# A fused two-layer decoder on eight cores: less filler around the mLSTM gates, broadcast products of 128 rows, and one signal for log-sigmoid

## The chip, the cores and the metric

The kernel runs on the eight cores of one Trainium2 chip (trn2), one batch element per core; the cores do not talk to each other. The time is the device time of the slowest core, in microseconds (us), and a run is one execution of the whole program. TensorE's clock has two levels in this trace, 2.4 GHz (granted clock 1.00) and 1.2 GHz (0.50), and each core's level changes on its own.

## The reference, cut to what matters

Two pre-norm decoder layers over a tensor of 8 x 256 x 128: a linear recurrence, cross attention with 16 heads and a distance bias, and a routed expert network; then linear attention, an mLSTM over the context, and a second routed expert network. The change lies in the mLSTM (batch b, 4 heads of 32, 256 steps):

```
ig, fg = gate_input @ ig_kernel + ig_bias, gate_input @ fg_kernel + fg_bias
log_D  = cumsum(log_sigmoid(fg))[s] - cumsum(log_sigmoid(fg))[t] + ig[t]    # t <= s
m      = max over t of log_D
C      = (q k^T / sqrt(32)) * exp(log_D - m)
h      = (C / max(|sum C|, exp(-m))) @ v, normalised per head, times a weight
x      = x + h
```

## The kernel before, in words

Each engine has its own instruction stream, written by hand, with semaphores between them. The streams are built by the same sequence (`course`, L414 to L427): eight slots of attention with recurrence, projection and the first expert network mixed in by due times, then, one behind another, `combine` (the first experts' results), `middle` (linear attention and the mLSTM), `tail` (the mLSTM's normalisation) and `second_moe` (the last expert network). Inside `middle` a `yield` with a number orders the pieces of one engine; nothing overlaps two of these last stages but what an engine has queued.

The mLSTM in `middle` goes in this order. TensorE makes the two gate rows for all 256 tokens (L1138, L1139; signal `gates_psum`), then the query-key products of the four heads (`qk`, L1143 and L1144). ScalarE takes |f|, exp(-|f|) and ln(1 + that) (L770 to L774), with a signal behind each. VectorE adds the input gate's bias (L1604), takes min(f, 0) (L1606), scans the forget gate into its cumulative sum (L1609), subtracts it (L1610), scans the running maximum `umax` (L1611; first `m_ready`) and adds the two (L1613; second `m_ready`). These six rows have 4 partitions, one for a head.

TensorE must spread `umax` of one head over 128 partitions. It does so by a product with `row[:, h]`, a matrix of 4 x 128 that is -1 in row h and 0 elsewhere (L1159, one product for a head, 4 rows deep). Between the second and third head it transposes `u36` (L1156), which VectorE copies into `uT` (L1616). ScalarE then makes the decay matrix of each head (L782, L783), GpSimd cuts its upper triangle (L614), VectorE multiplies with the query-key products (L1624), and TensorE weighs the values (`weigh_m`, L1165 to L1167). In `tail` VectorE works out the variance (to L1656, signal `hvar_ready`), GpSimd the inverse root (L620), and VectorE the new x and its layer norm (L1242 to L1254); `second_moe` begins when TensorE transposes that (L823) and takes routing (L1184) and the first up products (L1195).

Where TensorE would stand idle it runs filler, products of zeros with zeros into a bank that nobody reads (`keep_clock`, L813 to L818). One such product, as every product of 32-bit floats here, is two passes in the trace. There are 10 behind the query-key products (L1149), 3 behind the broadcasts (L1160), and 5 and 9 in `tail`, on both sides of a wait for `hvar_ready` (L1176 to L1178). TensorE takes its instructions in order, so what stands behind the filler waits until the filler is through.

Buffers are cleared once by GpSimd in `set_buffers` (L519 to L526), in slot 0. SyncE issues all loads; `row` comes behind the large `later_pack` (L488 and L489), after the second slot's attention operands.

Of the kernel before, what the change touches and what calls it, by code (L numbers as in the profile page):

```python
# [18 lines left out]
ACT = mybir.ActivationFunctionType  # L19
AX_X = mybir.AxisListType.X  # L20

P = 128
B, S, D = 8, 256, 128
# [10 lines left out]
MH, MD = 4, 32  # L34
# [74 lines left out]
def decoder(nc, a, out):  # L109
    with ExitStack() as ctx:  # L110
        def sb(name, shape, dt=F32):
            return ctx.enter_context(nc.sbuf_tensor(name, shape, dt))

        def sig(name, per):
            return Signal(nc, ctx, name, per)
# [3 lines left out]
        bank = [ctx.enter_context(nc.psum_tensor(f"bank{i}", [P, 512], F32)) for i in range(8)]  # L119
# [14 lines left out]
        att_pack, (w_x, b_xqk, center, w_route, wo_nat, bo_col, before, to_spot, from_spot, spot_head, spot_sum,  # L134
                   dscale, bv_row, bo_row) = packed("att_pack", ATT_PACK)
        later_pack, (earlier_and_ones, lower, pick, w_l, wg_raw, bg_l, b_up, gk_raw, onw) = packed("later_pack", LATER_PACK)
        row = sb("row", [MH, MH, P])
        b_rnn_half = sb("b_rnn_half", [P, 3 * EH])
        b_rnn_twice = sb("b_rnn_twice", [P, EH])
        bq_scaled = sb("bq_scaled", [P, 1])  # L140
# [14 lines left out]
        gbias = sb("gbias", [36, 1])  # L155
# [91 lines left out]
        ctxT = sb("ctxT", [P, S])  # L247
        ctx_tok = sb("ctx_tok", [P, NT, MH, MD + 1])
        rows = scratch(0, 8, S, rows=MH)
        ig, fsum, fmin, fabs, fln, fcum, umax, mrow = (rows[:, i] for i in range(8))  # L250
        u36 = sb("u36", [36, S])
        uT = sb("uT", [P, NT, 36])
        efm = sb("efm", [P, NT, MH])
# [20 lines left out]
        buffers_set = ctx.enter_context(nc.semaphore("buffers_set"))  # L274
# [85 lines left out]
        qs_ready = sig("qs_ready", HD // 2)  # L360
        lin_fold = sig("lin_fold", HD // 2)
        gates_psum = sig("gates_psum", 1)
        fabs_ready = sig("fabs_ready", 1)
        fexp_ready = sig("fexp_ready", 1)
        fln_ready = sig("fln_ready", 1)
        m_ready = sig("m_ready", 2)
        uT_psum = sig("uT_psum", 1)
        uT_ready = sig("uT_ready", 1)
# [2 lines left out]
        mb_psum = sig("mb_psum", MH)  # L371
# [55 lines left out]
            second_moe()  # L427

        RNN_LOADS, LOADS, LATER_LOADS = 1, 1, 5
        CONSTS, BUFFERS, PREPARED, LATER_OPS = 4, 6, 4, 8  # L430

        def setup_load(eng, dst, src, arrived):
            eng.dma_start(dst, src).then_inc(arrived, 16)
# [79 lines left out]
        def _(pool):  # L513
# [5 lines left out]
            def set_buffers():  # L519

                nc.gpsimd.memset(v_pad[:, :, :, 0, :], 0.0).then_inc(buffers_set, 1)
                nc.gpsimd.memset(v_pad[:, :, :, 1:, HD:HV], 1.0).then_inc(buffers_set, 1)
                nc.gpsimd.memset(v_pad[:, :, :, 1:, HV:], 0.0).then_inc(buffers_set, 1)
                nc.gpsimd.memset(ctx_tok[:, :, :, MD:MD + 1], 1.0).then_inc(buffers_set, 1)
                nc.gpsimd.memset(u36[:], 0.0).then_inc(buffers_set, 1)
                nc.gpsimd.memset(chosen[:], 0.0).then_inc(buffers_set, 1)  # L526

            def inverse_root(j, k):
# [99 lines left out]
        def _(act):  # L628
# [115 lines left out]
            def middle():  # L744
                k = 0
# [21 lines left out]
                turn_out(4, bank[7], k)  # L767
                yield 0.505
                act.wait_ge(gates_psum.sem, 1)
                nc.scalar.activation(fabs, bank[3][32:32 + MH, 0:S], ACT.Abs, bias=gbias[32:32 + MH, 0:1]).then_inc(fabs_ready.sem, 1)  # L770
                act.wait_ge(fabs_ready.sem, 1)
                nc.scalar.activation(fabs, fabs, ACT.Exp, scale=-1.0).then_inc(fexp_ready.sem, 1)
                act.wait_ge(fexp_ready.sem, fexp_ready.at(k, 1))
                nc.scalar.activation(fln, fabs, ACT.Ln, bias=1.0).then_inc(fln_ready.sem, 1)  # L774
                yield 0.55
                act.wait_ge(uT_ready.sem, uT_ready.at(k, 1))
                nc.scalar.activation(efm[:], uT[:, :, 32:32 + MH], ACT.Exp, scale=-1.0).then_inc(efm_ready.sem, 1)
# [29 lines left out]
        def _(pe):  # L807
# [3 lines left out]
            def half(n):  # L811
                return slice(n * S, (n + 1) * S)

            def keep_clock(products, idle=6):


                for _ in range(products):
                    nc.tensor.matmul(bank[idle][:, 0:S], idle_zeros[:, 0:P], idle_zeros[:], start=True, stop=True)  # L818
# [258 lines left out]
            def middle():  # L1077
                k = 0
# [67 lines left out]

                for h in range(MH):
                    qk(h)
                keep_clock(10)  # L1149
                yield 0.535  # L1150
                pe.wait_ge(buffers_set, BUFFERS)
                for h in range(MH):
                    if h == MH // 2:
                        pe.wait_ge(m_ready.sem, m_ready.at(k, 2))
                        for n in range(NT):
                            last = nc.tensor.transpose(bank[7][:, n * 36:(n + 1) * 36], u36[:, tok(n)], ident[0:36, 0:36])  # L1156
                        last.then_inc(uT_psum.sem, 1)
                    pe.wait_ge(m_ready.sem, m_ready.at(k, 1))
                    nc.tensor.matmul(bank[5 + h // 2][:, half(h % 2)], row[:, h], umax, start=True, stop=True).then_inc(mb_psum.sem, 1)  # L1159
                keep_clock(3, 3)  # L1160

                def weigh_m(h):
# [10 lines left out]

            def tail():
                yield 0.0
                keep_clock(5)  # L1176
                pe.wait_ge(hvar_ready.sem, 1)
                keep_clock(9)  # L1178

            def second_moe():  # L1180
                turn(5, bank[7], 0)
# [37 lines left out]
        def _(dve):  # L1219
# [335 lines left out]
            def middle():  # L1555
                k = 0
# [45 lines left out]
                yield 0.50  # L1602
                dve.wait_ge(gates_psum.sem, gates_psum.at(k, 1))
                nc.vector.tensor_scalar(ig, bank[3][0:MH, 0:S], gbias[0:MH, 0:1], None, ALU.add)  # L1604
                dve.wait_ge(fabs_ready.sem, 1)
                link(nc.vector.tensor_scalar(fmin, bank[3][32:32 + MH, 0:S], gbias[32:32 + MH, 0:1], 0.0, ALU.add, ALU.min))  # L1606
                yield 0.512
                dve.wait_ge(fln_ready.sem, fln_ready.at(k, 1))
                link(nc.vector.tensor_tensor_scan(fcum, fmin, fln, 0.0, ALU.add, ALU.subtract))  # L1609
                link(nc.vector.tensor_tensor(u36[0:MH, :], ig, fcum, ALU.subtract))  # L1610
                nc.vector.tensor_tensor_scan(umax, u36[0:MH, :], u36[0:MH, :], -BIG, ALU.max, ALU.max).then_inc(m_ready.sem, 1)  # L1611
# [77 lines left out]
def _layout(inp):  # L1689
# [27 lines left out]
    for h, (r, g, m) in enumerate(SPOT):  # L1717
        for d in range(HV):
# [4 lines left out]
                spot_head[spot, h] = 1  # L1723
            else:
                spot_sum[spot, h] = 1
    row = np.zeros((MH, MH, P), np.float32)
    for h in range(MH):
        row[h, h] = -1
    shared = {
# [58 lines left out]
```

## Time and profile before

| | |
|---|---|
| median of the 3 runs | 351.71 us (350.17 to 351.89) |
| the profiled execution | 350.84 us |
| span of its slowest core (core 6) | 349.1 us, 8391 instructions |
| outside the span | 1.7 us |
| busy, core 6 | TensorE 319.0 us (91%), ScalarE 241.4 (69%), VectorE 236.4 (68%), GpSimd 69.9 (20%) |
| mean granted clock | 0.941 (core 3) to 0.970 (cores 1 and 5) |

The spans of the eight cores run from their own first to their own last instruction; a time inside a core is counted from that core's first instruction. A busy share of TensorE says little here, since filler counts as busy. In the timeline's rows "x20" is a count of passes, and the brackets tell how long an engine stood idle before and what released it.

### The profile page before, as it was taken

The numbers are of one execution on the slowest core, as the hardware profiler recorded it, in microseconds if no ns is written. First come the engines' busy times: TensorE is split into PE (matmuls) and PEld (weight loads), VectorE is DVE, ScalarE is ACT, GpSimd is POOL, SyncE is SP. The second block draws the span as 40 slices with busy tenths as digits, with TensorE's granted clock in tenths as the row PEclk, the third lists the DMA queues.
The fourth block names the chain that finished last, engine by engine and source line by source line (L and its number), as shares of the span: only waits on it lengthen the run. The fifth ranks groups of instructions, "written<-read, shape, count | busy, mean of one in ns | idle before, by whom it ended". The sixth has DMA issues, their size and how long they took to land.

```text
span 349.1 us, 8391 instructions; the slowest of 8 cores (344.5 to 349.1 us)
## 1 busy us (share of the span) xinstructions
PE 319.0 (91%) x2825; PEld 256.4 (73%) x2825; DVE 236.4 (68%) x969; ACT 241.4 (69%) x558; POOL 69.9 (20%) x94
## 2 busy tenths in 40 slices
PE   6864598999999999999999999999988998998996
PEld 3653485787677877877877777788857786887996
DVE  4266468969989978989987987767637584344212
ACT  1573059999999899989989989988972321305451
POOL 4142231232350232214214113000000130120000
PEclk9988559999999999999999999999999999779999
DMA  7802606916717506704304304924040000000000
GB/s 179 276 26 76 155 5 159 291 49 165 186 45 166 142 3 153 171 27 124 74 3 126 74 3 116 242 82 123 0 122 3 0 0 2 0 0 2 1 3 15
DMA packets 26115, 29.57 MB, mean 85 GB/s; under 512 B 2764, under 2 KB 21460, under 8 KB 24792
## 3 DMA queue, kind: packets, MB, share of 16 engines
q1 hardware_dynamic: 26072, 29.03, 32.3%
q8 instruction: 23, 0.38, 0.5%
q14 instruction: 20, 0.16, 0.2%
HBM read 24.70 MB, written 4.33 MB: 83 GB/s over the span
## 4 chain that ended last, share of the span: by engine, by line
PE 66%; DVE 12%; ACT 8%; issue 7%; DMA 4%; POOL 1%; SPq 1%; DVEq 0%; ACTq 0%; POOLq 0%
PE bank L924 12%; PE bank L1009 8%; PE bank L946 8%; PE bank L844 6%; PE bank L905 6%; PE bank L818 6%; ACT prob L694 4%; PE bank L1195 4%; PE bank L1028 3%; DMA kr<-bounce_k 2%; PE bank L853 2%; PE bank L823 2%; DVE mix L1299 2%; ACT pT L681 1%; DVE n_rnn_xn L1254 1%
## 5 line engine op out<-in xcount | busy, mean ns | idle before, releaser
L694 ACT ACTIVATE prob<-mix,mneg 128x256 f32<-128x256 f32 x256 | 120.3, 512 | 7.5 <-DVE mneg L1403 7.2
L1403 DVE CUSTOM_DVE_ANT_0 mix<-bank,nb 128x256 f32<-128x256 f32 x256 | 97.2, 418 | 20.7 <-PE bank L905 14.9
L924 PE MATMUL bank<-rnn_pack,prob 128*128 128x128 f32 x512 | 81.2, 281 | 0.1
L681 ACT COPY pT<-bank 128x512 f32<-128x512 f32 x112 | 65.1, 581 | 4.9 <-PE bank L924 4.4
L924 PEld LDWEIGHTS bank<-rnn_pack,prob 128*128 128x128 f32 x512 | 57.5, 142 | 14.8 <-issue 11.8
L905 PE MATMUL bank<-kr,qr 72*128 72x256 bf16 x256 | 50.2, 279 | 2.2 <-DMA kr<-bounce_k 2.0
L946 PE MATMUL bank<-pT,v_pad 128*32 128x128 f32 x1024 | 41.2, 278 | 3.1 <-ACT pT L681 3.0
L946 PEld LDWEIGHTS bank<-pT,v_pad 128*32 128x32 f32 x1024 | 24.3, 109 | 18.7 <-issue 10.6
L818 PE MATMUL bank<-idle_zeros 128*128 128x256 f32 x124 | 34.1, 431 | 2.2 <-POOL phalf L517 1.3
L844 PE MATMUL bank<-n_rnn_xnT,rnn_pack 128*128 128x256 f32 x96 | 31.6, 440 | 1.8 <-ACT n_rnn_xnT L635 0.9
L905 PEld LDWEIGHTS bank<-kr,qr 72*128 72x128 bf16 x256 | 25.1, 101 | 9.8 <-DMA kr<-bounce_k 2.4
L1009 PE MATMUL bank<-w_down,hid 128*128 128x128 f32 x256 | 31.1, 275 | 0.0
L818 PEld LDWEIGHTS bank<-idle_zeros 128*128 128x128 f32 x124 | 25.9, 216 | 6.7 <-POOL phalf L517 1.3
L1009 PEld LDWEIGHTS bank<-w_down,hid 128*128 128x128 f32 x256 | 30.2, 192 | 0.4
L649 ACT ACTIVATE mix<-bank,b_rnn_half 128x256 f32<-128x256 f32 x48 | 21.0, 477 | 8.5 <-PE bank L844 8.3
L844 PEld LDWEIGHTS bank<-n_rnn_xnT,rnn_pack 128*128 128x128 f32 x96 | 18.4, 223 | 5.3 <-ACT mix L649 1.9
L800 ACT ACTIVATE hid<-bank,later_pack 128x256 f32<-128x256 f32 x32 | 13.1, 476 | 11.9 <-PE bank L1195 11.7
L1403 DVE DVE_READ_ACCUMULATOR2_ANT mneg<- 128x1 f32 x256 | 21.2, 83 | 0.0
L1681 DVE SCALAR_TENSOR_TENSOR x_e<-bank,gate,x_e 128x128 f32<-128x128 f32 x16 | 4.9, 345 | 20.2 <-PE bank L1009 20.2
L563 POOL TENSOR_TENSOR mix<-mix,qk_p 128x512 f32<-128x512 f32 x7 | 8.1, 1163 | 47.7 <-DVE qk_p L1351 47.7
L853 PE MATMUL bank<-rnn_pack,mix 128*128 128x128 f32 x64 | 9.9, 303 | 8.1 <-DVE mix L1310 8.1
L635 ACT COPY n_rnn_xnT<-bank 128x256 f32<-128x256 f32 x10 | 3.8, 380 | 19.5 <-PE bank L823 19.4
(247 smaller groups left out, 458.9 us busy)
## 6 DMA issues: line engine op xcount, KB each, us to landing
qr<-bounce_q SPq DMA_DIRECT2D x24, 192.0 KB
kr<-bounce_k SPq DMA_DIRECT2D x24, 192.0 KB
w_up<-in_w_up SPq DMA_DIRECT2D x8, 512.0 KB, 8.3
w_down<-in_w_down SPq DMA_DIRECT2D x8, 512.0 KB, 10.5
nb<-in_dist SPq DMA_DIRECT2D x8, 256.0 KB, 7.0
bounce_q<-qk_p SPq DMA_DIRECT2D x8, 192.0 KB, 2.1
bounce_k<-qk_p SPq DMA_DIRECT2D x8, 192.0 KB, 2.3
later_pack<-in_later_pack SPq DMA_DIRECT2D x1, 1028.5 KB
```

What stands on the lines that cost most here:

```text
L649: last = nc.scalar.activation(dst[:, e], gate_bank(k, g)[:, e * S:(e + 1) * S], ACT.Tanh, bias=b_rnn_half[:, g * EH + e:g * EH + e + 1], s ...
L681: nc.scalar.copy(pT[:, unit % PT_RING], bank[TURN + unit % 2][:]).then_inc(pT_act.sem, 1)
L694: last = nc.scalar.activation(prob[:, unit % PROB_RING, j], sc[:, unit % SC_RING, j], ACT.Exp, scale=-1.0, bias=mneg[:, k % 2, col:col + 1])
L818: nc.tensor.matmul(bank[idle][:, 0:S], idle_zeros[:, 0:P], idle_zeros[:], start=True, stop=True)
L844: last = nc.tensor.matmul(gate_bank(k, g)[:, half(e)], w_rnn[:, c * P:(c + 1) * P], n_rnn.xnT[:], start=True, stop=True)
L853: last = nc.tensor.matmul(bank[RNN][:, tok(n)], hT[:, e, tok(n)], wd_rnn[:, e], start=(e == 0), stop=(e == EH - 1))
L905: last = nc.tensor.matmul(bank[SCORE + unit % 2][:, half(j)], qr[:, k % 2, h, tok(qt)], kr[:, k % 2, h, :], start=True, stop=True)
L924: last = nc.tensor.transpose(bank[TURN + unit % 2][:, tok(NT * j + kt)], prob[:, unit % PROB_RING, j, tok(kt)], ident[:])
L946: last = nc.tensor.matmul(bank[VALUE][g * GROUP:(g + 1) * GROUP, to:to + P], window, pT[:, unit % PT_RING, tok(NT * j + kt)], start=first, ...
L1009: last = nc.tensor.matmul(to[:, tok(n)], hid[:, e % HID_RING, c, tok(n)], w_down[:, e, c], start=(c == 0), stop=(c == FC - 1))
L1195: last = nc.tensor.matmul(bank[2 * (e % 2) + c2][:, half(c)], w_up[:, e, f:f + P], n_moe.xnT[:], start=True, stop=True)
L1403: last = nc.vector.tensor_tensor_reduce(sc[:, unit % SC_RING, j], bank[SCORE + unit % 2][:, j * S:(j + 1) * S], nb[:, k, qt], 1.0, BIG, AL ...
```

## The change

The number of filler products behind the query-key products goes from 10 to 5, and in `tail` from 5 and 9 to 4 and 8. `row` becomes 128 x 128 for a head (the same four rows, and 124 rows of zeros), and the running maximum goes into a tile of its own with 128 partitions, `umax_t`, which GpSimd clears in `set_buffers`; the product of L1159 is then 128 rows deep, with the same result. The three signals between the steps of log-sigmoid become one, `forget_steps`, that counts to 3.

```
-        row = sb("row", [MH, MH, P])
+        row = sb("row", [P, MH, P])
+        umax_t = sb("umax_t", [P, S])
...
+        umax = umax_t[0:MH, :]
...
-        CONSTS, BUFFERS, PREPARED, LATER_OPS = 4, 6, 4, 8
+        CONSTS, BUFFERS, PREPARED, LATER_OPS = 4, 7, 4, 8
...
                 nc.gpsimd.memset(u36[:], 0.0).then_inc(buffers_set, 1)
+                nc.gpsimd.memset(umax_t[:], 0.0).then_inc(buffers_set, 1)
...
-                nc.scalar.activation(fabs, bank[3][32:32 + MH, 0:S], ACT.Abs, bias=gbias[32:32 + MH, 0:1]).then_inc(fabs_ready.sem, 1)
-                act.wait_ge(fabs_ready.sem, 1)
-                nc.scalar.activation(fabs, fabs, ACT.Exp, scale=-1.0).then_inc(fexp_ready.sem, 1)
-                act.wait_ge(fexp_ready.sem, fexp_ready.at(k, 1))
-                nc.scalar.activation(fln, fabs, ACT.Ln, bias=1.0).then_inc(fln_ready.sem, 1)
+                nc.scalar.activation(fabs, bank[3][32:32 + MH, 0:S], ACT.Abs, bias=gbias[32:32 + MH, 0:1]).then_inc(forget_steps.sem, 1)
+                act.wait_ge(forget_steps.sem, 1)
+                nc.scalar.activation(fabs, fabs, ACT.Exp, scale=-1.0).then_inc(forget_steps.sem, 1)
+                act.wait_ge(forget_steps.sem, 2)
+                nc.scalar.activation(fln, fabs, ACT.Ln, bias=1.0).then_inc(forget_steps.sem, 1)
...
                 for h in range(MH):
                     qk(h)
-                keep_clock(10)
+                keep_clock(5)
...
-                    nc.tensor.matmul(bank[5 + h // 2][:, half(h % 2)], row[:, h], umax, start=True, stop=True).then_inc(mb_psum.sem, 1)
+                    nc.tensor.matmul(bank[5 + h // 2][:, half(h % 2)], row[:, h], umax_t[:], start=True, stop=True).then_inc(mb_psum.sem, 1)
...
             def tail():
                 yield 0.0
-                keep_clock(5)
+                keep_clock(4)
                 pe.wait_ge(hvar_ready.sem, 1)
-                keep_clock(9)
+                keep_clock(8)
...
-                dve.wait_ge(fabs_ready.sem, 1)
+                dve.wait_ge(forget_steps.sem, 1)
...
-                dve.wait_ge(fln_ready.sem, fln_ready.at(k, 1))
+                dve.wait_ge(forget_steps.sem, 3)
...
-    row = np.zeros((MH, MH, P), np.float32)
+    row = np.zeros((P, MH, P), np.float32)
```

## Rows read from the trace of the kernel before

**Rows 1.** All cores: span in us, mean granted clock.
```profile
core 0: 348.3 us, clock 0.966
core 1: 345.8 us, clock 0.970
core 2: 346.7 us, clock 0.966
core 3: 348.6 us, clock 0.941
...
core 6: 349.1 us, clock 0.956
```

**Rows 2.** Chain that ended last, core 6, mLSTM: start, us, what.
```profile
290.14 0.04 issue
...
293.09 4.51 PE bank L818 x20
```

**Rows 3.** Timeline, core 6, from the gates to the decay.
```profile
294.86 0.68 DVE L1611 TENSOR_TENSOR_SCAN mix<-u 4x256 f32<-4x256 f32 x1
...
298.94 0.23 DVE L1616 COPY uT<-bank 128x72 f32<-128x72 f32 x1 [2.95 <-PE bank L1156]
```

**Rows 4.** Stretches of core 6 (start:end length, busy; third from the end PEclk).
```profile
293.02:297.53 4.51, 4.51 (x24) 3.71 (x20) 2.38 (x5) 0.55 (x2) 0.00 (x0) 1.00 0.00 0
297.53:300.44 2.91, 2.91 (x14) 2.03 (x14) 0.40 (x2) 1.21 (x5) 0.09 (x1) 1.00 0.00 0
300.44:303.85 3.41, 3.41 (x14) 3.05 (x13) 2.23 (x4) 1.61 (x6) 1.55 (x4) 0.50 0.00 0
```

**Rows 5.** Core 1: broadcast, weighing, tail, second experts (to their last up product).
```profile
297.61:301.55 3.94, 3.91 (x18) 2.58 (x17) 0.97 (x4) 2.25 (x8) 0.82 (x2) 1.00 0.00 0
301.55:304.25 2.70, 2.70 (x25) 2.70 (x25) 1.66 (x3) 0.56 (x2) 0.81 (x2) 1.00 0.00 0
304.25:312.98 8.73, 7.19 (x36) 5.88 (x36) 4.34 (x18) 0.37 (x1) 2.45 (x2) 1.00 0.00 0
312.98:339.01 26.03, 25.52 (x167) 23.39 (x167) 7.05 (x27) 13.36 (x32) 0.00 (x0) 1.00 0.01 2
```

**Rows 6.** Core 6, the same four stretches.
```profile
297.53:302.10 4.57, 4.57 (x17) 3.34 (x17) 1.52 (x5) 2.81 (x9) 1.23 (x3) 0.82 0.00 0
302.10:307.09 4.99, 4.99 (x26) 4.98 (x24) 1.11 (x2) 0.00 (x0) 0.41 (x1) 0.50 0.00 0
307.09:316.29 9.20, 8.74 (x35) 7.22 (x36) 4.34 (x18) 0.37 (x1) 2.45 (x2) 0.80 0.00 0
316.29:342.32 26.03, 25.53 (x167) 23.39 (x167) 7.05 (x27) 13.38 (x32) 0.00 (x0) 1.00 0.01 2
```

**Rows 7.** The first stretch of core 2, and the fourth of core 0.
```profile
297.20:302.32 5.12, 5.12 (x17) 3.71 (x17) 2.08 (x5) 2.81 (x9) 1.64 (x4) 0.72 0.00 0
...
313.73:341.45 27.72, 27.21 (x168) 24.56 (x167) 7.05 (x27) 13.68 (x32) 0.00 (x0) 0.94 0.01 2
```

**Rows 8.** Passes of the broadcast and of the filler by their lines: ns min/median/max.
```profile
L1159 PE MATMUL bank<-mix,row x8: 374/374/478, 297.5 to 299.6; 4*128 4x256 f32 x8
...
L818 PE MATMUL bank<-idle_zeros x124: 379/379/795, 1.3 to 314.8; 128*128 128x256 f32 x124
```

**Rows 9.** Timeline, core 1, the end of tail.
```profile
304.25 6.29 PE L818 MATMUL bank<-idle_zeros 128*128 128x256 f32 x28
...
311.61 0.44 PE L823 MATMUL bank<-rnn_pack,n_moe_xn 128*128 128x128 f32 x2 [1.08 <-DVE n_moe_xn L1254]
```

**Rows 10.** Setup on core 6: GpSimd, SyncE's issue of `row`, two stretches.
```profile
12.14 0.62 POOL L542 TENSOR_SCALAR mix<-mix 128x512 f32<-128x512 f32 x1 [4.46 <-ACT mix L649]
...
60.08 0.43 SPq L433 DMA_DIRECT2D row<-in_row  x1
...
60.00:64.00 4.00, 4.00 (x56) 3.13 (x57) 3.39 (x20) 3.58 (x9) 0.00 (x0) 1.00 0.97 195
...
72.00:76.00 4.00, 4.00 (x40) 2.96 (x39) 2.37 (x11) 3.85 (x11) 1.16 (x1) 1.00 0.02 7
```

More of the change, by code:

```diff
@@ L249, in decoder @@
         rows = scratch(0, 8, S, rows=MH)
-        ig, fsum, fmin, fabs, fln, fcum, umax, mrow = (rows[:, i] for i in range(8))
+        ig, fsum, fmin, fabs, fln, fcum, _, _ = (rows[:, i] for i in range(8))
+        umax = umax_t[0:MH, :]
         u36 = sb("u36", [36, S])
@@ L362, in decoder @@
         gates_psum = sig("gates_psum", 1)
-        fabs_ready = sig("fabs_ready", 1)
-        fexp_ready = sig("fexp_ready", 1)
-        fln_ready = sig("fln_ready", 1)
+        forget_steps = sig("forget_steps", 1)
         m_ready = sig("m_ready", 2)
```

## The prediction, made before the changed kernel was run

> **What bounds the kernel now.** I read the spans of the cores first, since the slowest one is the metric [rows 1]: core 6 sets the end with 349.1 us, the profiled execution took 350.84, so 1.7 us lie outside the span. Cores 6 and 3 also have the two lowest mean clocks. Then the chain that ended last, from the gates on [rows 2]: behind the query-key products it runs through 20 passes of filler, 4.51 us, and only then through the first broadcast. So in the stage that the change touches, TensorE's own filler ends last. What it hides stands in the timeline [rows 3]: the scan of the running maximum, the last thing that the broadcast needs, is over at 294.86 + 0.68 = 295.54, while the first broadcast starts at 297.53 [rows 6]. TensorE could have begun 2 us before. What follows waits for TensorE alone: VectorE stood idle for 2.95 us before it copied `uT` [rows 3].
>
> The third view is the clock, and it has to be read core by core. On core 6 it is 1.00 during the filler and the broadcasts, and falls to 0.50 at 300.44, right behind a stretch that held the eight passes of 4 rows, two small transposes and little else [rows 4]. Core 1 kept 1.00 through all four stretches from the first broadcast to the last up product: 3.94 + 2.70 + 8.73 + 26.03 = 41.40 us [rows 5]. Core 6 needed 4.57 + 4.99 + 9.20 + 26.03 = 44.79 [rows 6]; the weighing, 24 passes, took 4.99 at half clock against 2.70. The loss is 3.39 us. Core 2 lost 5.12 - 3.94 = 1.18, say 1.2, in the first stretch [rows 7]. Core 0 kept its clock up to the second experts and lost there: 27.72 against 26.03, 1.69 us [rows 7]. The three cores left out of [rows 1] and core 3 repeat these patterns: 3 that of core 6, 7 that of core 2, 4 that of core 0, 5 that of core 1. Without these losses the ends would be: core 0 348.3 - 1.7 = 346.6, core 1 345.8, core 6 349.1 - 3.4 = 345.7, core 2 346.7 - 1.2 = 345.5, core 3 348.6 - 3.4 = 345.2; core 5 goes with core 1, cores 4 and 7 lie lower. So six cores are within 1.4 us of each other, and which of them loses clock decides the time.
>
> **The change, part by part.** *Five filler products fewer behind the query-key products.* Ten passes of 4.51/20 = 0.2255 us are 2.26 us [rows 2]; the filler would end at 293.09 + 2.26 = 295.35. Next late is VectorE's running maximum at 295.54; with a handover of 0.04 to 0.05, as from VectorE to the transposes before [rows 2], the broadcast starts at 295.60 in place of 297.53. That is 1.93 us earlier, on every core. The second `m_ready` is one small VectorE operation later and is needed only behind two heads of broadcasts. Everything behind it (copy, decay, cut, product, weighing, tail) moves along, since it waited for TensorE. Bounds: 1.7 if the handover is slow, 2.0 if it costs nothing. The cover that is gone: any delay on ScalarE or VectorE in log-sigmoid is now paid one for one.
>
> *Broadcasts of 128 rows.* A pass with 4 rows has a median of 374 ns, one of the filler with 128 rows 379 [rows 8]: 5 ns each over 8 passes, 0 to 0.04 us; I take 0. What it may give is clock. During the filler, which is 128 rows deep, core 6 held 1.00 for 4.51 us; behind the 4-row stretch it fell [rows 4]. If the deeper passes count like filler, the fall at this place goes: 3.39 us back on cores 3 and 6, 1.2 on cores 2 and 7, nothing on the other four. Bounds 0 and all of that; I take all, because the filler is the nearest row: same width, same depth, also mostly zeros.
>
> *Tail: 5 and 9 products become 4 and 8.* At full clock 28 passes of filler took 6.29 us, and TensorE still stood bare for 1.08 before the transposes [rows 9]. Four passes fewer, 4 x 6.29/28 = 0.9 us, make that about 2.0 bare. The filler is not on the path there, so nothing is gained on a core at full clock. On cores 3 and 6 the filler ran slowly and covered all of it, up to a delay below 0.5 us; with their clock back they come to this gap too. It is where cores 0 and 4 lost 1.69 us in the second experts [rows 7], 2 of the 6 that came with a bare stretch of about 1.1. With 2.0, I estimate that half to two thirds of all eight lose it. Bounds for one core: 0, and 3.39 if the clock stays down longer, as it did on core 6 [rows 6].
>
> *Setup.* The new clear of 128 x 256 is one more small operation, and GpSimd stood idle for 4.46 us before its next work behind the clears [rows 10], which hides it. Cost 0; if that cover were gone at most 0.6 us, as the operation of 128 x 512 there. `row` grows from 8 to 256 KB. At the 195 GB/s of its neighbourhood the 248 KB more are 1.3 us of transfer; the queue was nearly empty from 72 on [rows 10], ahead of the next slot's operands, and `row` is needed at 295. SyncE's issue takes 0.43 us now [rows 10]; it waits for nothing in a hurry behind it. I take 0 for both, with 1.3 as the upper bound.
>
> *One signal for three.* The same waits at the same places; 0, within 0.1 either way.
>
> **The sum.** Every core's clean end moves by -1.93: core 0 to 344.7, core 1 to 343.9, core 6 to 343.8, core 2 to 343.6, core 3 to 343.3. With one loss of 1.69 these are 346.4, 345.6, 345.5, 345.3, 345.0; with the long loss of 3.39 they are 348.1 to 346.7. With six cores near the top and a loss on most, the slowest lies between 346.4 and 347.3; I take 346.9. With 1.7 outside that is 348.6, 2.2 less than the profiled execution. The median of the three runs lies 0.87 above that execution, and 351.71 - 2.2 would be 349.5. Between both I say 349.1.
>
> **A rule against it.** The Trainium skill, page "Perfetto Trace Analysis", section "Matmul Optimizations", says that TensorE's power follows its utilization, so that products should come back to back in batches; by that rule, taking filler out in two places gives clock away, and the sum would be that of the long loss or of the last case below. The trace agrees for the tail, where bare stretches precede the falls on cores 0 and 4; for the filler ahead of the broadcasts no row decides, since only about 0.25 us become bare there.
>
> **The rivals.**
> - *Forecast (chance 0.50):* the fall behind the broadcasts goes, single losses in the tail set the end: 348.4 to 349.9, 349.1.
> - *Clean (0.12):* no late core loses in the tail. Core 0 ends at 344.7, and 346.4 to 347.3 with what lies outside. For: the clock held on four of six cores with 1.1 us bare. Against: the bare stretch nearly doubles.
> - *Long loss (0.27):* on a core near the top the clock falls in the tail and stays down well into the second experts, 3.39 us. 348.1 + 1.7 = 349.8, up to 350.7 with the 0.87 of the median: little to tell from before. For: core 6 stayed down for three of its stretches; a bare stretch ahead of the second experts leaves little that could raise it.
> - *The broadcasts don't help (0.05):* the deeper passes leave the clock as it was, core 6 keeps its 3.39, and only the 1.93 come: 350.84 - 1.93 = 348.9, up to 349.8 by the median.
> - *Slower (0.06):* with less filler the clock falls already in the mLSTM and, over the longer bare stretch, does not come back before the second experts. It decides if a core of the top three is down from the weighing to the first up products: 346.6 - 1.93 + 3.39 + 2 x 1.69 = 351.4, 353.1 with the outside and 354.0 with the 0.87. Against: three 128-row batches (5 products, the broadcasts, 3 products) stand between.
>
> **How the numbers follow.** A measurement of this kernel tells about 0.5% from no change, 1.8 us: faster means below 349.95, slower above 353.5. The forecast (nearly all of it), the clean case and half of the case without help are faster, 0.61; the long loss, the rest and part of the last case are the same, 0.34; slower 0.05. The range takes in the clean case at its upper end, the bounds of the shift, and the long loss with the transfer's bound in part: 347.3 to 351.0. No case of the other sign holds much, so no second range is needed.
>
> **What would show it.** Right: the first broadcast starts within 0.1 us of the end of the running maximum's scan, and the filler before it ends earlier; the weighing takes 2.7 us on all cores, with 1.00 granted; the bare stretch before the last transposes is near 2 us; more than two cores have 27.7 us or more for the second experts. Wrong: a core still at 0.50 in the weighing (the broadcasts), fewer cores falling in the second experts than before (the tail), slot 2 of the attention starting later (the load of `row`), or a broadcast that waits for anything but the running maximum.

## The result, and the profile after

The changed kernel takes 349.71 us, the kernel before 351.45 us (medians of 12 runs each, on one chip), which is 1.7 us less. The ratio of the two is 0.9946, with a 95% interval of 0.9931 to 0.9962: 0.54% faster. That lies just beyond the 0.5% that the prediction set as the bound, and the interval reaches to both sides of it. The profiled execution took 349.72 us, its span is 348.0, so 1.7 us lie outside as before.

The view of the cores (span, mean granted clock) answers to [rows 1]:

```profile
core 0: 344.9 us, clock 0.970
core 1: 343.8 us, clock 0.960
core 2: 348.0 us, clock 0.966
core 3: 345.3 us, clock 0.975
...
core 6: 345.3 us, clock 0.956
core 7: 345.8 us, clock 0.955
```

Seven cores end by 345.8, and one, core 2, ends 2.2 us later and alone makes the time. Before, three cores stood within 0.8 us at the top. The chain that ended last (start, us, what), in the same place as [rows 2]:

```profile
295.78 0.69 DVE umax_t L1612
296.60 1.10 PE bank L1160 x4
...
300.53 0.41 PE bank L1166 x2
```

The 20 passes of filler are gone from the chain. It now runs through VectorE's scan of the running maximum and from there straight to the broadcast. (All lines behind the new clear are one higher than before.) The timeline of core 2 (start, us, engine, line, what; in brackets the idle time ahead of it and who ended that) says the same, and answers to [rows 3] and [rows 9]:

```profile
293.94 2.42 PE L819 MATMUL bank<-idle_zeros 128*128 128x256 f32 x10
...
295.78 0.68 DVE L1612 TENSOR_TENSOR_SCAN umax_t<-u 4x256 f32<-4x256 f32 x1
...
296.60 1.10 PE L1160 MATMUL bank<-umax_t,row 128*128 128x256 f32 x4 [0.24 <-DVE umax_t L1612]
...
297.98 0.23 DVE L1617 COPY uT<-bank 128x72 f32<-128x72 f32 x1 [1.07 <-PE bank L1157]
...
303.23 5.73 PE L819 MATMUL bank<-idle_zeros 128*128 128x256 f32 x24
310.60 0.44 PE L824 MATMUL bank<-rnn_pack,n_moe_xn 128*128 128x128 f32 x2 [1.64 <-DVE n_moe_xn L1255]
```

The filler ends at 296.36, the scan at 296.46, and the broadcast starts 0.14 behind the scan. VectorE's idle time ahead of `uT` fell from 2.95 to 1.07. In the last two rows stands what the change took from the tail: TensorE is bare for 1.64 us before the last transposes, against 1.08 on a core at full clock before [rows 9].

The windows of core 2 and of core 1 in the four stretches of [rows 5, 6] (start:end, length, then busy time of PE, PEld, DVE, ACT and POOL; third from the end the granted clock). Core 2:

```profile
296.60:300.53 3.93, 3.70 (x17) 2.67 (x17) 1.29 (x5) 2.26 (x8) 0.83 (x2) 1.00 0.00 0
300.53:303.23 2.70, 2.70 (x25) 2.70 (x25) 1.66 (x3) 0.56 (x2) 0.82 (x2) 1.00 0.00 0
303.23:312.37 9.14, 7.00 (x33) 5.45 (x32) 4.34 (x18) 0.37 (x1) 2.45 (x2) 0.94 0.00 0
312.37:341.20 28.83, 28.33 (x167) 25.35 (x168) 7.06 (x27) 13.71 (x32) 0.00 (x0) 0.90 0.01 2
```

Core 1, in the same profiled execution:

```profile
295.61:299.54 3.93, 3.70 (x17) 2.67 (x17) 1.29 (x5) 2.25 (x8) 0.82 (x2) 1.00 0.00 0
299.54:302.24 2.70, 2.70 (x25) 2.70 (x25) 1.66 (x3) 0.56 (x2) 0.81 (x2) 1.00 0.00 0
302.24:310.97 8.73, 8.02 (x33) 6.30 (x32) 4.34 (x18) 0.37 (x1) 2.44 (x2) 0.80 0.00 0
310.97:336.99 26.02, 25.52 (x167) 23.38 (x167) 7.06 (x27) 13.37 (x32) 0.00 (x0) 1.00 0.01 2
```

The broadcasts and the weighing take 3.93 and 2.70 on both, at 1.00; all eight cores agree to 0.02. The 4.99 of core 6 before is nowhere to be found. Core 1 goes through the four stretches in 41.38 us; core 2 needs 44.60, and its 3.22 of loss lie wholly behind the bare stretch: the clock is at half from 311.23, between the transposes and the routing, to 318.05, well into the second experts. Core 0 loses the smaller sum there, as a core did before [rows 7]:

```profile
310.36:338.08 27.72, 27.21 (x168) 24.54 (x168) 7.06 (x27) 13.68 (x32) 0.00 (x0) 0.94 0.01 2
```

The stretches at half clock of the two, core 2 first and then core 0:

```profile
311.23:318.05 6.82, 6.55 (x17) 5.40 (x18) 2.56 (x13) 3.57 (x8) 0.00 (x0) 0.50 0.00 0
311.00:314.41 3.41, 3.41 (x10) 2.67 (x9) 2.17 (x11) 3.17 (x6) 0.00 (x0) 0.50 0.00 0
```

Core 2's begins 0.63 us behind the start of the last transposes (310.60) and lasts 6.8 us; core 0's begins 2.00 us behind theirs (309.00) and lasts 3.4. The two sizes of loss, 3.2 and 1.69 us, go with these two lengths.

**Where the time went.** From the start of the last gate pass to the first broadcast core 6 before took 5.70 us (291.83 to 297.53); core 2 now takes 3.86 (292.74 to 296.60): 1.84 less, as on every core. The slowest core's stretch fell from 44.79 to 44.60. Its last gate pass began 0.91 later, which the runs could not tie to the change (below). Together 0.91 - 1.84 - 0.19 = -1.12, and that is 350.84 to 349.72. So the shift came whole, and of the clock that came back in the weighing nearly all was lost again behind the tail. Medians here are taken over all executions of a kernel and ratios over those in which no die ran long at a lower clock, and in the profiled execution of e3b cores 2 and 3 were held at a lower clock and are left out of its counts.

### The profile page after: what moved, and what is told of

Read it like the earlier page. It is cut to its first block, busy times and chain, and to the rows that moved or that the text cites. A ratio compares the mean times of both kernels' runs of the same rounds, so it can differ in the third digit from the quotient of the medians.

```text
span 348.0 us, 8364 instructions; the slowest of 8 cores (343.5 to 348.0 us)
## 1 busy us (share of the span) xinstructions
PE 314.1 (90%) x2811; PEld 251.5 (72%) x2811; DVE 236.7 (68%) x969; ACT 241.7 (69%) x558; POOL 70.1 (20%) x95
## 4 chain that ended last, share of the span: by engine, by line
PE 62%; DVE 13%; ACT 9%; issue 8%; DMA 4%; POOL 2%; SPq 1%; DVEq 0%; POOLq 0%; ACTq 0%
PE bank L925 12%; PE bank L1010 8%; PE bank L947 8%; PE bank L906 6%; PE bank L845 6%; PE bank L1196 5%; ACT prob L695 4%; PE bank L1029 3%; DMA kr<-bounce_k 2%; PE bank L854 2%; PE bank L824 2%; DVE mix L1300 2%; ACT pT L682 2%; DVE mix L1306 1%; DVE mix L1404 1%
## 5 line engine op out<-in xcount | busy, mean ns | idle before, releaser
L819 PE MATMUL bank<-idle_zeros 128*128 128x256 f32 x110 | 28.6, 409 | 2.3 <-POOL phalf L517 1.3
L819 PEld LDWEIGHTS bank<-idle_zeros 128*128 128x128 f32 x110 | 21.7, 204 | 5.9 <-POOL phalf L517 1.3
L1196 PE MATMUL bank<-n_moe_xnT,w_up 128*128 128x256 f32 x64 | 17.9, 433 | 0.0
```

The lines of the kernel that those rows point to most:

```text
L1196: last = nc.tensor.matmul(bank[2 * (e % 2) + c2][:, half(c)], w_up[:, e, f:f + P], n_moe.xnT[:], start=True, stop=True)
```

## The experiments

They ask three things: which part of the gain belongs to the shorter filler and which to the deeper broadcasts; whether the tail's missing filler costs what the two give; and whether the new losses can be had out. In each profile the same two things are counted: cores whose clock falls in the broadcasts or the weighing, and cores that lose 1.7 us or more behind the tail's filler, nearly all of it in the second experts. Numbers in the table are products of filler (two passes each).

| kernel | filler behind the query-key products | rows of the broadcasts | filler in the tail | median us | ratio to before [95%] | cores that lose in the second experts |
|---|---|---|---|---|---|---|
| before | 10 | 4 | 5, 9 | 351.45 | 1 | 2 of 8 |
| changed | 5 | 128 | 4, 8 | 349.71 | 0.9946 [0.9931, 0.9962] | 12 of 24 (three profiles) |
| e1 | 5 | 4 | 5, 9 | 350.59 | 0.9963 [0.9929, 0.9996] | 0 of 8 |
| e2 | 10 | 128 | 5, 9 | 350.09 | 0.9967 [0.9949, 0.9985] | 4 of 8 |
| e3 | 5 | 128 | 5, 9 | 347.49 | 0.9885 [0.9856, 0.9914] | 1 of 8 |
| e3b, the same | 5 | 128 | 5, 9 | 348.05 | 0.9921 [0.9884, 0.9957] | 3 of 6 |
| e4 | 5 | 128 | 4, 8, 2 | 347.32 | 0.9906 [0.9870, 0.9941] | 0 of 8 |
| e4b, the same | 5 | 128 | 4, 8, 2 | 346.96 | 0.9892 [0.9849, 0.9934] | 0 of 8 |
| e5 | 5 | 128 | 2, 4 | 349.84 | 0.9957 [0.9942, 0.9973] | 8 of 8 |
| e6 | 0 | 128 | 5, 9 | 349.18 | 0.9924 [0.9902, 0.9946] | 3 of 8 |
| e7 | 5 | 128 | 5, 9, 2 | 347.92 | 0.9905 [0.9874, 0.9935] | 0 of 8 |
| e8 | 10 | 4 | 4, 8 | 352.44 | 1.0025 [0.9999, 1.0052] | 6 of 8 |

Kernels e1 to e4 ran on one chip; e3b, e5, e6 and a control on a second; e4b, e7, e8 and a control on a third. The medians are of 6 runs for e3, e4b, e5 and e6 and of 12 for the others, and each ratio is to the kernel before on the same chip, so from one chip to another the ratios are to be compared. All compute the whole reference.

**e1: the shorter filler alone**, on the kernel before.

```
-                keep_clock(10)
+                keep_clock(5)
```

> The kernel before with one edit: 5 filler products behind the query-key products in place of 10; the broadcasts stay 4 rows deep and the tail keeps 5 and 9 products. Theory (the wait for filler and the clock are two separate gains): the first broadcast comes 1.85 us after the last gate pass's start plus 2.0 as in the changed kernel (3.86 us from the start of the last gate pass, 5.70 before), on all cores, but with less work of full depth around the shallow broadcasts the granted clock falls to 0.50 from the weighing on, on three or more cores, 3.4 us or more each; the time is about as before, 350.0 to 351.5. Rival (the filler is the whole gain, the depth of the broadcasts does nothing): the time equals the changed kernel's, 349.7, and no more cores are low in the weighing than in the changed kernel (none).

The first broadcast came 3.86 us behind the start of the last gate pass, as in the changed kernel, with four rows and three signals. So the shift belongs to the filler, and neither the deeper broadcasts nor the single signal takes part in it. The clock did not do what was expected: one core of eight fell in the weighing, not three or more. But that one sets the end. Core 7 (from the first broadcast to its second experts; columns as above):

```profile
296.26:300.18 3.92, 3.92 (x17) 2.56 (x17) 1.28 (x5) 2.25 (x8) 0.82 (x2) 0.95 0.00 0
300.18:305.18 5.00, 5.00 (x25) 5.00 (x24) 1.66 (x3) 0.56 (x2) 0.81 (x2) 0.50 0.00 0
305.18:315.09 9.91, 9.45 (x37) 7.78 (x36) 4.34 (x18) 0.37 (x1) 2.44 (x2) 0.75 0.00 0
```

It loses 3.48 us and ends at 347.9, with the next core at 345.2. The gain of 1.84 is there on every core, and one core's clock takes more than that. In time alone e1 and the changed kernel cannot be told apart (0.9963 and 0.9946, with intervals that overlap), so the rival, that the shorter filler is the whole gain, is not settled here but by e3.

**e2: the deeper broadcasts alone** (the changed kernel with the three old counts).

```
-                keep_clock(5)
+                keep_clock(10)
...
-                keep_clock(4)
+                keep_clock(5)
...
-                keep_clock(8)
+                keep_clock(9)
```

> The changed kernel with its filler as before (10 behind the query-key products, 5 and 9 in the tail): only the broadcasts of 128 rows, the clear, the larger load and the one signal remain of the change. Theory: weighing at 1.00 on all eight cores, 2.7 us; the first broadcast at 5.70 us from the start of the last gate pass as before; gain by the clock alone, 0.4 to 1.0 us against before, 350.5 to 351.0. Rival (depth does nothing to the clock): about one core in two is low somewhere between the broadcasts and the end of the weighing, and the time is that of before, 351.5. Rival (the load of row or the clear costs): slower than before by up to 1.3.

The first broadcast came 5.62 us behind the last gate pass (292.18 to 297.80), where it was 5.70 before: next to nothing. No core was at half clock through the weighing; core 7 came nearest, with 2.89 in place of 2.70, as its clock fell 0.4 us before the end. Four cores lost 1.69 in the second experts. The time, 350.09, is a little better than the 350.5 to 351.0 that was expected. Core 0, the weighing and the second experts:

```profile
301.64:304.35 2.71, 2.71 (x25) 2.71 (x25) 1.67 (x3) 0.57 (x2) 0.81 (x2) 1.00 0.00 0
...
313.08:340.80 27.72, 27.22 (x168) 24.57 (x168) 7.06 (x27) 13.64 (x32) 0.00 (x0) 0.94 0.01 2
```

With ten products of filler in both, one core of eight fell here, and that at the very end, where 7 of 16 fell with four rows (before, e8). So the depth does bring the clock back in the weighing, and cores then fall one stage later, as the prediction said of cores that come to the tail's gap at full clock.

**e3 and e3b: both, with the tail's filler kept.**

```
-                keep_clock(4)
+                keep_clock(5)
...
-                keep_clock(8)
+                keep_clock(9)
```

> The changed kernel with 5 and 9 filler products in the tail in place of 4 and 8. Theory of the prediction (the shorter tail filler costs clock): TensorE is bare for 1.1 us before the last transposes on a core at full clock, fewer cores fall in the second experts, no long loss; 0.3 to 0.8 us faster than the changed kernel, 349.0 to 349.4. Rival (on cores whose clock falls behind the weighing, filler at 0.50 sets the end of the tail, and the cut is there for them): on those cores the last transposes wait for filler, 0.3 to 0.7 us later than in the changed kernel, and the time is the same or up to 0.5 slower, 349.7 to 350.2.

> The changed kernel with 5 and 9 filler products in the tail again, now beside the changed kernel on the same chip. Theory (the cut in the tail costs clock on the slowest core): 1.0 to 2.2 us faster than the changed kernel, 347.3 to 348.7. Rival (the difference seen before was one of chips): within 0.5 us of the changed kernel.

On the chip of e1 and e2 the two parts together give 4.0 us (0.9885), more than the 1.3 and 1.2 of each alone, and more than was expected: 347.49 in place of 349.0 to 349.4. In the profiles each part alone leaves cores at half clock, one in the weighing (e1) or four in the second experts (e2). One core in eight lost 1.70 in e3. The interval of e3 (0.9856 to 0.9914) lies wholly below that of e1 (0.9929 to 0.9996), so with the short filler the depth is worth time. On the second chip the gain is smaller, 2.8 us (0.9921 [0.9884, 0.9957]), and the changed kernel beside it has 0.9934 [0.9905, 0.9964]: the two cannot be told apart there, and the 1.0 to 2.2 us that were expected between them are not shown. Three cores of the six that count lost 1.69.

**e4 and e4b: the changed kernel with the missing two products put behind a later wait**, the one for the variance that the last transposes' input is made from.

```
                 keep_clock(8)
+                pe.wait_ge(var_ready[5].sem, 1)
+                keep_clock(2)
```

> The changed kernel with 2 more filler products in the tail behind a wait for the variance of the last layer norm, about 1.4 us before its result is there: filler where TensorE stands bare. Theory (the bare stretch ahead of the second experts is what takes the clock there): the second experts take 26.0 us on nearly all cores, the end lies at the cores' clean ends, 347.5 to 348.7, 1.0 to 2.0 us faster than the changed kernel. Rival (the clock falls there for another reason): as many cores as in the changed kernel with 27.7 us or more, 349.7; and on cores at 0.50 the 4 passes delay the transposes by 0.3 to 0.6 us.

> Again the changed kernel with 2 more filler products behind the wait for the last variance, beside the changed kernel on one chip. Theory: no core loses 1.7 us or more in the second experts, 1.2 to 2.2 us faster than the changed kernel, about 347.3. Rival: within 0.5 us of it.

There are as many products as in the tail before, 14, but the bare stretch is now cut in two. Core 1 of e4b:

```profile
301.03 5.73 PE L819 MATMUL bank<-idle_zeros 128*128 128x256 f32 x24
306.98 1.13 PE L819 MATMUL bank<-idle_zeros 128*128 128x256 f32 x4 [0.21 <-DVE n_moe_ve L1251]
...
308.39 0.44 PE L824 MATMUL bank<-rnn_pack,n_moe_xn 128*128 128x128 f32 x2 [0.29 <-DVE n_moe_xn L1257]
```

0.21 and 0.29 us stand bare instead of 1.64, and none of 16 cores lost its clock in the second experts. (On five of the 16 the clock fell in the tail itself, and there the filler holds the transposes up by 0.39 us.) The ratios on the third chip are 0.9892 [0.9849, 0.9934] and, for the changed kernel, 0.9957 [0.9932, 0.9983]. This is the fastest version seen: 346.96 beside 349.75 for the changed kernel on the same chip, and 347.32 on the other. Against e3 on the same chip (347.49) the times don't tell it apart; the count does, 0 of 24 cores with a third piece (e4, e4b, e7) against 7 of 22 with 14 products in two pieces behind 128-row broadcasts and at most 5 products (e3, e3b, e6).

**e5: the tail's filler halved** (2 and 4).

```
-                keep_clock(4)
+                keep_clock(2)
...
-                keep_clock(8)
+                keep_clock(4)
```

> The changed kernel with 2 and 4 filler products in the tail in place of 4 and 8: the bare stretch ahead of the last transposes grows by 12 passes, from 1.6 to about 4.2 us. Theory (the bare stretch takes the clock): six or more of eight cores lose 1.7 to 3.4 us in the second experts, the time is 350.2 to 351.5, the gain of the change is gone. Rival (where the clock falls has little to do with the filler in the tail): as many cores as in the changed kernel, 349.7.

All eight cores lost, two of them 1.69 and six 2.4 to 3.2. Core 3, the timeline of the tail:

```profile
303.76 1.99 PE L819 MATMUL bank<-idle_zeros 128*128 128x256 f32 x8 [0.90 <-DVE mstat L1657]
309.11 0.44 PE L824 MATMUL bank<-rnn_pack,n_moe_xn 128*128 128x128 f32 x2 [3.35 <-DVE n_moe_xn L1255]
```

How long TensorE stands bare differs between the cores of one kernel: where the clock is at half for part of the filler, the filler lasts longer and covers the gap. So the count is best taken by each core's own stretch before the last transposes, over all 14 profiles. "Long" is a fall of 6.8 us, as on core 2 above.

| stretch before the last transposes | cores | of these lose | long |
|---|---|---|---|
| under 0.4 us, since the filler ran partly at half clock | 25 | 0 | 0 |
| at full clock, cut in two (e4, e4b, e7) | 16 | 0 | 0 |
| 1.1 us (before, e1, e2, e3, e3b, e6) | 38 | 13 | 0 |
| 1.6 us (changed, e8) | 23 | 18 | 7 |
| 3.4 us (e5) | 7 | 7 | 5 |

The one core left is core 5 of e5, whose clock fell in the tail and was not back by the gap; it lost as well. So a longer bare stretch brings more falls, and the long ones stand only behind stretches longer than the 1.1 us of before. The time of 349.84 is below the 350.2 to 351.5 that was expected, and level with the changed kernel's (0.9957 beside 0.9934): once one core carries the long loss, seven more cost little, since the slowest core alone counts.

**e6: no filler behind the query-key products**, with the tail's kept.

```
-                keep_clock(5)
...
-                keep_clock(4)
+                keep_clock(5)
...
-                keep_clock(8)
+                keep_clock(9)
```

> The changed kernel with 5 and 9 products in the tail and no filler at all behind the query-key products: TensorE is bare for about 2.5 us before the first broadcast. Theory (the broadcast waits for the running maximum now): the first broadcast starts at 3.86 us from the start of the last gate pass, as with 5 products, so nothing is gained; but the granted clock falls behind the bare stretch, on three or more cores between the broadcasts and the end of the weighing, and the time is 348.5 to 350.5 against 347.5 with 5. Rival (the filler still holds the broadcast up): it starts earlier than 3.7 us and the time is below 347.3. Rival (the 128-row broadcasts hold the clock by themselves): no core low in the weighing, 347.5.

Core 3, the start of the broadcasts in the timeline (one line is gone, so the numbers are one lower than in the changed kernel):

```profile
296.06 1.95 PE L1159 MATMUL bank<-umax_t,row 128*128 128x256 f32 x4 [2.60 <-DVE umax_t L1611]
```

The same core, the stretch behind it in the windows:

```profile
296.06:299.58 3.52, 3.52 (x9) 2.44 (x10) 0.71 (x3) 0.89 (x4) 0.00 (x0) 0.52 0.02 5
```

The first broadcast is still 3.86 us behind the gate pass, now with 2.60 us of waiting for the scan ahead of it. So with five products the filler hides nothing any more and VectorE's running maximum sets the start: less filler gains no time. But seven cores of eight fell to half clock at the broadcasts and took 5.1 to 5.2 us for that stretch in place of 3.92. The five products that are left are what holds the clock there. In time that is not to be seen: 0.9924 beside 0.9921 for e3b on the same chip. The loss at the broadcasts is only 1.1 to 1.2 us on seven cores, and the slowest core is one of three that also lost in the second experts.

**e8: the tail's cut alone**, on the kernel before.

```
-                keep_clock(5)
+                keep_clock(4)
...
-                keep_clock(9)
+                keep_clock(8)
```

> The kernel before with the tail's filler alone cut, 4 and 8 products in place of 5 and 9; the 10 products behind the query-key products and the 4-row broadcasts stay. Theory (the tail's cut costs clock on cores that come to it at full clock, and gives at most 0.4 us on cores that come at half clock): three or more of the cores without an earlier fall lose 1.7 to 3.4 us in the second experts; the slowest core is one that already lost 3.4 in the weighing or one of these, so the time is 0 to 1.0 us above before, 351.4 to 352.4. Rival (the cut is a gain by itself, since filler at half clock held the tail up): 0.3 us or more below before.

Six cores of eight lost behind the tail's filler, three of them about 3.3 and three about 1.7. Core 4, the weighing and the second experts:

```profile
303.39:306.10 2.71, 2.71 (x25) 2.71 (x25) 1.67 (x3) 0.57 (x2) 0.81 (x2) 1.00 0.00 0
...
315.24:344.13 28.89, 28.39 (x167) 25.41 (x168) 7.05 (x27) 13.68 (x32) 0.00 (x0) 0.90 0.01 2
```

In time it is 0.25% slower, with an interval that just touches no change, and three cores fell at the broadcasts or in the weighing, as four did before. So this part of the change gains nothing in any run, and its cost alone, 0.9 us by the ratio, is not clear of the noise. What the profiles show is the number of cores that fall.

**e7: both, the tail's old filler and two products more behind the later wait.**

```
-                keep_clock(4)
+                keep_clock(5)
...
-                keep_clock(8)
+                keep_clock(9)
+                pe.wait_ge(var_ready[5].sem, 1)
+                keep_clock(2)
```

> The changed kernel with 5 and 9 products in the tail and 2 more behind the wait for the last variance: the bare stretch at full clock is the smallest of all, about 0.3 us. Theory: the clock holds into the second experts on all cores as with 4, 8 and 2; on cores that come at half clock the filler delays the transposes by about 1.0 us (4 passes of 0.43 us more than with 5 and 9 delayed 0.39, less what overlaps); these are not always the slowest, so 347.0 to 348.0, no better than 4, 8 and 2. Rival: more filler is better without a limit, below 347.0.

No core lost in the second experts, but three took 42.64 us for the four stretches in place of 41.38. Core 3 is one of them:

```profile
302.66 8.84 PE L819 MATMUL bank<-idle_zeros 128*128 128x256 f32 x32
311.34 0.38 PE L824 MATMUL bank<-rnn_pack,n_moe_xn 128*128 128x128 f32 x2
```

Its clock fell behind the weighing, so the filler ran slowly, and 32 passes of it lasted longer than what they cover: no idle time stands before the transposes, and the delay is 1.26. With 28 passes (e3, e4) it is 0.39 on such cores, with 24 nothing. More filler is thus not simply safer, though in time e7 (0.9905) and e4b (0.9892) cannot be told apart.

**The controls: the changed kernel again, beside e3b and beside e4b.**

> The changed kernel itself, as the control beside the next three on one chip: 0.9946 of the time before, within the interval 0.993 to 0.996, some 349.7; no core low in the weighing; two or three cores of eight with 27.7 us or more in the second experts, of which sometimes one loses over 3 us.

> The changed kernel again, as the control of this group: 0.993 to 0.996 of before, 349.0 to 349.8, no core low in the weighing, two to four cores of eight losing 1.7 us or more in the second experts.

They gave 349.30 (0.9934 [0.9905, 0.9964]) and 349.75 (0.9957 [0.9932, 0.9983]). With the first profile that is three profiled executions: no core of 24 fell in the broadcasts or the weighing; 12 lost in the second experts (two in the first profile, then four and six, more than the two or three and the two to four that were expected), four of these 3.2 to 3.3; and in all three the slowest core was one of those four (348.0, 349.1 and 346.6 us).

## Why the prediction was right, and where it was not

**Filler behind the query-key products: right, a little large.** VectorE's running maximum is next late, as it said; e6 shows that it is the last limit there. The shift is 1.84, not 1.93, since the handover took 0.14 and not 0.05, which is also just beyond the 0.1 us that the prediction named as its sign. The shift lies within the bounds given, and e1 shows that it comes from this part alone.

**Broadcasts of 128 rows: right.** The price of a pass is 379 ns (the row of the line below), the same as the filler's [rows 8], or 0.04 us in all:

```profile
L1160 PE MATMUL bank<-umax_t,row x8: 379/379/483, 296.6 to 298.6; 128*128 128x256 f32 x8
```

The clock came back as the prediction took it: with 128 rows and five products of filler none of 72 cores (nine profiles) fell in the broadcasts or the weighing; with four rows and ten products 7 of 16 fell (before, e8). What was not foreseen is that the shorter filler with four rows does nearly as well by count, 1 of 8 in e1, so at five products the counts alone do not decide between filler and depth. At ten products they are 1 of 8 with the depth (e2) against those 7 of 16. The depth is still what the time needs: e1's one core sets its end, and e3, with the depth added, is 3.1 us below it on the same chip.

**Tail: the share about right, the size of the term wrong.** "I estimate that half to two thirds of all eight lose it": 12 of 24 did, but only two of eight in the first profile, no more than before, where the sign named was more than two. Nor do all eight come to the gap at full clock, as the prediction supposed: on 8 of the 24 the clock falls in the tail already, and of the 16 others 12 lose. And the term that went into the sum was the single loss of 1.69, and the forecast read "single losses in the tail set the end". In all three profiled executions the slowest core carried 3.2 to 3.3: what set the end is the mechanism of the rival of the long loss, which had 0.27. Its place was right too, the clock falls ahead of the second experts and stays down well into them. That the median still came at 349.7, between the two cases, is because the long loss, 349.8 at the least by the prediction's figures, lies so close to the forecast's end: that the time agrees with the forecast is in this part luck. A third of the cores that fall (4 of 12) fall long, and in all three executions the slowest core is one of them; the prediction counted how many cores lose, and not how large the largest of several losses is. Its sum took the cut to bring more falls of the size seen on cores 0 and 4; the table under e5 shows that the longer bare stretch brings long ones too, 7 of 18 falls against 0 of 13.

The bare stretch was mis-sized as well: 1.64 in place of 2.0. The second piece of filler waits for VectorE's `mstat` and starts 2.01 us behind the start of the first (in e5: 301.75 to 303.76), so that the two passes taken from the first piece do not bring the second forward by their whole length: the filler ends 6.29 - 5.73 = 0.56 earlier and not 0.9.

**Setup and signals: right, at nothing that can be seen.** SyncE's issue of `row` and GpSimd's clear in the changed kernel (start, us, what), which answer to [rows 10]:

```profile
7.44 0.30 POOL L526 MEMSET umax_t<- 128x256 f32 x1
...
12.25 0.62 POOL L543 TENSOR_SCALAR mix<-mix 128x512 f32<-128x512 f32 x1 [4.46 <-ACT mix L650]
...
60.88 0.84 SPq L433 DMA_DIRECT2D row<-in_row  x1
```

The clear takes 0.30 and GpSimd still idles 4.46 behind it. The issue takes 0.84 in place of 0.43. The start of the last gate pass is at 291.84 on the mean of 88 cores with the large `row` (11 profiles) and at 291.7 on 24 with the small one (3 profiles), where the means of single profiles run from 291.2 to 292.4 and from 291.3 to 292.0: a delay of 0.1 is not resolved, while the 1.3 that the prediction kept as a bound would show. The changed kernel's three profiles have 292.4, 292.2 and 291.5.

**The rule against it.** Rows of this case give filler its worth in both places: 8 of 8 cores lose with half the tail's filler (e5), 7 of 8 fall at the broadcasts with none ahead of them (e6). That agrees with the Trainium skill, page "Perfetto Trace Analysis", section "Matmul Optimizations", which wants products back to back because TensorE's power follows its utilization. It did not hold against the half that was taken out ahead of the broadcasts, where only about 0.24 us became bare and none of 72 cores fell. In the tail the case that the prediction gave to that rule, the long loss, is the one that came.

**The sum.** 349.71 measured, 349.1 predicted. Core 2's end without its loss is 348.0 - 3.2 = 344.8, and the prediction had 344.7 for its top core; to that it added 1.69 to 2.6, and the chip 3.2. That the first two agree so closely is chance, as the slowest cores of the other two profiles have 349.1 - 3.3 = 345.8 and 346.6 - 3.3 = 343.3. Of the two gains, about 1.84 and up to 3.39, the second is mostly given back: the deeper broadcasts keep the clock up, and the cut in the tail loses it on other cores one stage later.

## What to carry to other kernels

Filler that a chain of waits names as the last thing before a product is pure delay, and can be cut to the point where the next engine is last, but not further (e6). Filler that is off the chain costs nothing at full clock, and taking it out gains nothing; what it holds up is the clock of the stage behind it, so read its worth there, on every core, and place it at an intermediate wait so that no long bare stretch is left (e4) rather than adding more of it (e7). On several cores count the largest loss and not the typical one: a loss of 3.2 us on one core outweighs a gain of 1.84 on all eight.

## What was not expected of the hardware

**A fall that costs nothing.** On five of eight cores in the changed kernel's first profile (8 of 24 over the three) the clock falls behind the weighing, in the tail itself, and these cores are among the early ones. Core 1:

```profile
302.24 7.11 PE L819 MATMUL bank<-idle_zeros 128*128 128x256 f32 x24
309.60 0.44 PE L824 MATMUL bank<-rnn_pack,n_moe_xn 128*128 128x128 f32 x2 [0.25 <-DVE n_moe_xn L1255]
```

The filler takes 7.11 in place of 5.73 and so covers the gap, 0.25 in place of 1.64; the clock is at 1.00 again before the second experts. A fall of the clock is harmless or worth up to 3.2 us, depending on whether it meets filler or work.

**Same instructions, other clocks.** Core 0, 1 and 2 run the same program, and one loses 1.7, one nothing, one 3.2. What decides for a core was not found. The traces do show that the length of a fall goes with its start. Of the falls behind the tail's filler, over all 14 profiles, the 12 that begin before the last transposes start or up to 0.9 us behind that start all keep the clock at half for 6.8 us, and the 26 that begin 1.0 to 2.4 us behind it for 3.4 us. Why a fall begins where it does stays open.

**A level between.** In the profiled execution of e3b this stretch of core 3 has a granted clock of 0.81, neither 1.2 nor 2.4 GHz:

```profile
316.50:341.00 24.50, 24.50 (x141) 22.71 (x142) 4.05 (x13) 8.57 (x21) 0.00 (x0) 0.81 0.01 2
```

Core 2 shows the same, and cores 0 and 1 show 1.00 in these 24.5 us. The Trainium skill, page "TensorE: Matmul & The Clock Gate", Part 1 on the clock gate, tells of a limit of 13/16 that takes a whole die once three of its cores run dense products. The level agrees (13/16 = 0.81); its reach does not in this execution, where two cores of the four had it.
